# Adjacency of a graph kernel loaded through GpSimd's converting transfers instead of a staging ring with casts

**Trace summary.** One profiled execution on the slowest core, in us unless ns is written; L12 is line 12 of the kernel. 1 busy time (PEld: TensorE's weight loads), 2 busy tenths in 40 slices (PEclk: granted clock), 3 DMA queues, 4 the chain that ended last, 5 costly groups with the idle time before them and its releaser, 6 DMA issues.

```text
span 417.4 us, 7310 instructions
## 1 busy us (share of the span) xinstructions
PE 378.7 (91%) x2816; PEld 281.4 (67%) x2816; DVE 256.8 (62%) x794; ACT 142.9 (34%) x165; POOL 0.9 (0%) x8
## 2 busy tenths in 40 slices
PE   0295888798999999999999999999999999999993
PEld 0174666566768576776865575544778888888882
DVE  3777769449576676857762350112639987777775
ACT  1856456445555645556441230111401110000000
POOL 0000000000000000000000000000000000000000
PEclk9999899989999999999999999999999999999998
DMA  9999899987989979898830000000312001000000
GB/s 246 361 357 350 320 386 342 330 306 237 403 315 359 416 256 398 318 368 363 307 122 25 2 1 2 0 0 2 100 40 64 27 25 28 27 5 23 27 28 27
DMA packets 23538, 76.30 MB, mean 183 GB/s; under 512 B 1488, under 2 KB 14288, under 8 KB 15312
## 3 DMA queue, kind: packets, MB, share of 16 engines
q1 hardware_dynamic: 19280, 73.73, 48.1%
q10 hardware_dynamic: 4224, 2.10, 1.7%
HBM read 71.63 MB, written 4.19 MB: 182 GB/s over the span
## 4 chain that ended last, share of the span: by engine, by line
PE 66%; DMA 17%; DVE 12%; issue 2%; ACT 2%; SPq 1%; DVEq 0%
PE ps L557 27%; PE ps L483 20%; DMA stage<-in_adj_t 16%; PE ps L447 12%; DVE junk L636 5%; PE ps L500 4%; DMA turned<-in_wn 1%; PE ps L474 1%; DVE rows L677 1%; SPq L227 1%; PE ps L467 1%; DVE stats L653 1%; ACT a L305 1%; DVE a L642 1%; DVE rows L649 1%
## 5 line engine op out<-in xcount | busy, mean ns | idle before, releaser
L447 PE MATMUL ps<-xparts,a 128*128 128x256 f16 x1024 | 124.1, 280 | 18.2 <-ACT a L305 9.5
L447 PEld LDWEIGHTS ps<-xparts,a 128*128 128x128 fp8e4 x1024 | 101.7, 100 | 41.8 <-ACT a L305 13.7
L483 PE MATMUL ps<-a,gparts 128*128 128x512 fp8e4 x512 | 117.2, 381 | 0.0
L305 ACT ACTIVATE a<-stage 128x1536 fp8e4<-128x1536 int32 x64 | 94.7, 1481 | 61.9 <-DMA stage<-in_adj_t 61.8
L557 PE MATMUL ps<-stage,a 128*128 128x256 f16 x1024 | 112.6, 273 | 0.3 <-DVE rows L790 0.3
L557 PEld LDWEIGHTS ps<-stage,a 128*128 128x128 fp8e4 x1024 | 99.9, 98 | 12.6 <-DVE rows L790 0.6
L483 PEld LDWEIGHTS ps<-a,gparts 128*128 128x128 f16 x512 | 50.1, 98 | 56.3 <-issue 4.2
L636 DVE CUSTOM_DVE_ANT_0 junk<-stage 128x1024 bf16<-128x1024 uint32 x64 | 78.0, 1219 | 0.0
L790 DVE SCALAR_TENSOR_TENSOR rows<-ps,inv,rows 128x128 f32<-128x128 f32 x128 | 44.6, 349 | 18.1 <-PE ps L557 18.0
L642 DVE CAST a<-stage 128x512 fp8e4<-128x512 int32 x64 | 27.0, 422 | 42.0 <-DMA stage<-in_adj_t 41.6
L402 ACT ACTIVATE std<-mv,cols 128x1 f32<-128x1 f32 x32 | 9.4, 295 | 95.3 <-DVE mv L803 95.3
(11 more groups left out here) (61 smaller groups left out, 195.3 us busy)
## 6 DMA issues: line engine op xcount, KB each, us to landing
stage<-in_adj_t SPq DMA_DIRECT2D x64, 1024.0 KB, 7.0
rows<-in_x SPq DMA_DIRECT2D x4, 512.0 KB, 5.8
x_dram<-rows ACTq DMA_DIRECT2D x8, 256.0 KB, 11.8
out<-rows SPq DMA_DIRECT2D x7, 256.0 KB, 2.3
out<-rows SPq DMA_DIRECT2D x4, 64.0 KB, 1.5
w1t_sb<-in_w_t SPq DMA_DIRECT2D x1, 128.0 KB, 9.8
turned<-in_wn SPq DMA_DIRECT2D x1, 64.0 KB, 5.7
wn0t_sb<-in_wn_t SPq DMA_DIRECT2D x1, 64.0 KB, 10.1
```

The costliest lines, as they stand in the source:

```text
L305: nc.scalar.activation(a8[:, g, c * GT:c * GT + ACT_TILES, :], stage[:, n % SLOTS, 0:ACT_TILES * GW].rearrange("p (t i) -> p t i", t=ACT_T ...
L447: mm = pe.matmul(sums1[:, t, :], a8[:, s, j, t * P:(t + 1) * P], xparts[:, j, :], start=(j == 0 and t % 2 == 0), stop=(j == TILES - 1), sk ...
L483: mm = pe.matmul(ps[:, acc_bank(g), :], gparts[:, j, part * D:(part + 1) * D], a8[:, g, j, :], start=(first and j == jg * GT and part == 0 ...
```

**Timings so far.**

- median of 3 runs: 415.06 us (414.97 to 417.71)
- span of the profiled execution: 417.4 us
- TensorE busy (PE): 378.7 us, 91%
- VectorE busy (DVE): 256.8 us, 62%
- ScalarE busy (ACT): 142.9 us, 34%
- GpSimd busy (POOL): 0.9 us
- chain that ended last: PE 66%, DMA 17% (15.5% adjacency chunks), DVE 12%
- adjacency transfers: 64 of 1 MB, median 7.0 us from issue to landing
- read from HBM: 71.63 MB

**Task.**

```python
def reference(x, adj, w_self_0, w_neigh_0, w_self_1, w_neigh_1):   # x 4096x128 f32, adj 4096x4096 int32 of 0 and 1
    a = adj.astype(x.dtype)
    x = layernorm(x + (x + a @ x))
    def layer(h, w_self, w_neigh):
        return relu(h @ w_self.T + (a @ h) @ w_neigh.T)
    h = layer(layer(x, w_self_0, w_neigh_0), w_self_1, w_neigh_1)
    return layernorm(x + h)
```

**Change tried.** The staging ring, both casts and SyncE's loop go away. GpSimd issues one transfer per chunk, with int32 as source and fp8 as destination, straight into `a8`; none waits for a buffer, and only the first waits, for the second quarter of x. Each chunk has a semaphore of its own, which TensorE waits for. In place of the maximum over int32 words, VectorE ORs the fp8 bytes of each chunk as 32-bit words into one accumulator, a group later than the chunk is used; for the last group these eight ORs stand behind the last split of the first layer's rows. Two buffers that shared memory with the ring (`g1parts`, the second hidden tile) get memory of their own.

```diff
-            for n in range(SLOTS):
-                sp.dma_start(stage[:, n, :], adj_t[n]).then_inc(adj_in[n], 16)
...
-            with sp.Fori(0, rounds) as r:
-                for k in range(SLOTS):
-
-                    sp.wait_ge(cast_act, r * SLOTS + (k + 1))
-                    sp.wait_ge(cast_dve, r * SLOTS + (k + 1))
-                    sp.wait_ge(checked, r * SLOTS + (k + 1))
-                    sp.dma_start(stage[:, k, :], adj_t[bass.ds(r * SLOTS + (SLOTS + k), 1)].rearrange("o p c -> p (o c)")
-                                 ).then_inc(adj_in[k], 16)
...
+            pool.wait_ge(x_in[X_AHEAD - 1], 16)
+            for n in range(NCHUNK):
+                pool.dma_start(a8_chunks[:, n, :], adj_t[n]).then_inc(adj_in[n], 16)
...
-                nc.scalar.activation(a8[:, g, c * GT:c * GT + ACT_TILES, :],
-                                     stage[:, n % SLOTS, 0:ACT_TILES * GW].rearrange("p (t i) -> p t i", t=ACT_TILES),
-                                     ACT.Copy, saturate=False).then_inc(cast_act, 1)
...
-                pe.wait_ge(cast_act, s * CHUNKS + c + 1)
-                pe.wait_ge(cast_dve, s * CHUNKS + c + 1)
+                pe.wait_ge(adj_in[s * CHUNKS + c], 16)
...
-            def check_range(n):
-
-                dve.wait_ge(adj_in[n % SLOTS], 16 * (n // SLOTS + 1))
+            def check_binary(n):
+
+                dve.wait_ge(adj_in[n], 16)
+                words = a8_chunks[:, n, :].bitcast(U32)
                 if n:
                     dve.wait_ge(checked, n)
-                v = stage[:, n % SLOTS, :].bitcast(U32)
-                nc.vector.tensor_tensor_reduce(junk[:], v[:, 0:CW // 2], v[:, CW // 2:CW], 1.0, 0.0, ALU.add, ALU.max,
-                                               widest[:, n:n + 1]).then_inc(checked, 1)
-
-            def cast(n):
-                g, c = divmod(n, CHUNKS)
-                dve.wait_ge(adj_in[n % SLOTS], 16 * (n // SLOTS + 1))
-                nc.vector.tensor_copy(a8[:, g, c * GT + ACT_TILES, :], stage[:, n % SLOTS, ACT_TILES * GW:CW],
-                                      saturate=False).then_inc(cast_dve, 1)
+                nc.vector.tensor_tensor(seen[:], words if n == 0 else seen[:], words, ALU.bitwise_or).then_inc(checked, 1)
...
-                    n = s * CHUNKS + c
-                    if n >= EARLY:
-                        cast(n)
-                        check_range(n)
+                    if s:
+                        check_binary((s - 1) * CHUNKS + c)
...
             split_g0_lo(GROUPS - 1)
+            for c in range(CHUNKS):
+                check_binary(LAST * CHUNKS + c)
...
-            nc.vector.tensor_reduce(bound[:, 4:5], widest[:], AX.X, ALU.max).then_inc(peaks_ready, 1)
+            link(nc.vector.tensor_scalar(seen[:], seen[:], BINARY_SHIFT, BINARY_MASK,
+                                         ALU.logical_shift_right, ALU.bitwise_and))
+            link(nc.vector.tensor_reduce(seen_most[:], seen[:], AX.X, ALU.max))
+            nc.vector.tensor_scalar(bound[:, 4:5], seen_most[:], 0.0, None, ALU.is_gt).then_inc(peaks_ready, 1)
```

More of the change, by code:

```diff
@@ L44 @@
 NCHUNK = GROUPS * CHUNKS
-SLOTS = 3
 HELD = 5
-EARLY = 2
-ACT_TILES = 3
+X_AHEAD = 2
 EPS = 1e-5
-F8_EXACT = 16.0
 C_STATS, C_STD, C_NORM, C_TURN, C_COPY, C_SMALL, C_SPLIT, C_SELF, C_COPY_RT = 0, 1, 1, 2, 3, 4, 5, 6, 7
@@ L59 @@
 EXP_ONE = 1 << 23
+BINARY_SHIFT, BINARY_MASK = 6, 0x03030303
 def held_schedule():
@@ L92, in graph_layers @@
         a8 = sb("a8", [P, GROUPS, TILES, GW], F8)
-        stage = sb("stage", [P, SLOTS, CW], I32)
+        g1parts = sb("g1parts", [P, TILES, 2 * D], F16)
+        gen_stage = g1parts[:].rearrange("p t d -> p (t d)").bitcast(I32)[:, 0:CW]
         xparts = sb("xparts", [P, TILES, 2 * D], F16)
@@ L97, in graph_layers @@
         turned = sb("turned", [P, GW], F32)
-        junk = sb("junk", [P, CW // 2], BF16)
+        turned_b = sb("turned_b", [P, GW], F32)
         wn0t_sb = sb("wn0t_sb", [P, D], F32)
@@ L121, in graph_layers @@
         rstd = sb("rstd", [P, GT], F32)
-        widest = sb("widest", [P, NCHUNK], F32)
+        seen = sb("seen", [P, CW // 4], U32)
+        seen_most = sb("seen_most", [P, 1], F32)
         general = sb("general", [1, 1], I32)
@@ L134, in graph_layers @@
         g1 = xparts[:].bitcast(F32)
-        hidden_t = (turned[:], junk[:].bitcast(F32))
-        g1parts = stage[:].rearrange("p s c -> p (s c)").bitcast(F16)[:, 0:TILES * 2 * D].rearrange(
-            "p (t d) -> p t d", t=TILES)
+        hidden_t = (turned[:], turned_b[:])
+        a8_chunks = a8[:].rearrange("p g t i -> p (g t i)").rearrange("p (n c) -> p n c", n=NCHUNK)
         x_in = [sem(f"x_in{q}") for q in range(4)]
@@ L142, in graph_layers @@
         w_in = sem("w_in")
-        adj_in = [sem(f"adj_in{k}") for k in range(SLOTS)]
+        adj_in = [sem(f"adj_in{n}") for n in range(NCHUNK)]
         consts_ready = sem("consts_ready")
@@ L154, in graph_layers @@
         x_lo = sem("x_lo")
-        cast_act = sem("cast_act")
-        cast_dve = sem("cast_dve")
         checked = sem("checked")
@@ L233, in _ @@
             sp.dma_start(w1t_sb[:], w1_t).then_inc(w_in, 16)
-            rounds = (NCHUNK - SLOTS) // SLOTS
-            with sp.Fori(0, rounds) as r:
-                for k in range(SLOTS):
-                    sp.wait_ge(cast_act, r * SLOTS + (k + 1))
-                    sp.wait_ge(cast_dve, r * SLOTS + (k + 1))
-                    sp.wait_ge(checked, r * SLOTS + (k + 1))
-                    sp.dma_start(stage[:, k, :], adj_t[bass.ds(r * SLOTS + (SLOTS + k), 1)].rearrange("o p c -> p (o c)")
-                                 ).then_inc(adj_in[k], 16)
[L243 to L247, removed]
             half = TILES // 2
@@ L275, in _ @@
                         sp.wait_ge(gen_cast, layer * NCHUNK)
-                    sp.dma_start(stage[:, 0, :], adj_t[0]).then_inc(gen_in, 16)
+                    sp.dma_start(gen_stage, adj_t[0]).then_inc(gen_in, 16)
                     with sp.Fori(1, NCHUNK) as n:
                         sp.wait_ge(gen_cast, n + layer * NCHUNK)
-                        sp.dma_start(stage[:, 0, :], adj_t[bass.ds(n, 1)].rearrange("o p c -> p (o c)")).then_inc(gen_in, 16)
+                        sp.dma_start(gen_stage, adj_t[bass.ds(n, 1)].rearrange("o p c -> p (o c)")).then_inc(gen_in, 16)
                 sp.wait_ge(gen_out, TILES)
@@ L299, in _ @@
             nc.scalar.activation(bound[:, 1:2], peaks[:, 15:16], ACT.Sqrt, scale=float(D)).then_inc(bound_ready, 1)
-            def cast(n):
-                act.wait_ge(adj_in[n % SLOTS], 16 * (n // SLOTS + 1))
-                g, c = divmod(n, CHUNKS)
-                nc.scalar.activation(a8[:, g, c * GT:c * GT + ACT_TILES, :],
-                                     stage[:, n % SLOTS, 0:ACT_TILES * GW].rearrange("p (t i) -> p t i", t=ACT_TILES),
-                                     ACT.Copy, saturate=False).then_inc(cast_act, 1)
             def group_std(s):
@@ L337, in split_x @@
                                      ACT.Copy, scale=scale[:, 0:1]).then_inc(x_hi, 1)
-            for n in range(EARLY):
-                cast(n)
             act.wait_ge(scale_ready, 1)
@@ L367, in relu_h1 @@
                     act.wait_ge(rt_done, GROUPS)
-                elif g == 1:
-                    act.wait_ge(checked, NCHUNK)
-                else:
+                elif g > 1:
                     act.wait_ge(g1u_done, g - 1)
@@ L391, in _ @@
             act.wait_ge(scale_ready, 2)
-            act.wait_ge(checked, NCHUNK)
-            act.wait_ge(cast_dve, NCHUNK)
             for g in range(LAST):
@@ L756, in _ @@
             dve.wait_ge(checked, NCHUNK)
-            nc.vector.tensor_reduce(bound[:, 4:5], widest[:], AX.X, ALU.max).then_inc(peaks_ready, 1)
+            link(nc.vector.tensor_scalar(seen[:], seen[:], BINARY_SHIFT, BINARY_MASK,
+                                         ALU.logical_shift_right, ALU.bitwise_and))
+            link(nc.vector.tensor_reduce(seen_most[:], seen[:], AX.X, ALU.max))
+            nc.vector.tensor_scalar(bound[:, 4:5], seen_most[:], 0.0, None, ALU.is_gt).then_inc(peaks_ready, 1)
             make_scales(2, 1, 2, extra=1).then_inc(scale_ready, 1)
-            nc.vector.tensor_scalar(general[:], brow[0:1, 1:2], F8_EXACT, None, ALU.is_gt).then_inc(general_known, 1)
-            dve.wait_ge(cast_act, NCHUNK)
+            nc.vector.tensor_scalar(general[:], brow[0:1, 1:2], 0.5, None, ALU.is_gt).then_inc(general_known, 1)
             for g in range(LAST):
@@ L831, in gen_sums @@
                             dve.wait_ge(gen_in, n * 16)
-                            nc.vector.tensor_copy(gen_a, stage[:, 0, :].rearrange("p (t i) -> p t i", t=GT)
+                            nc.vector.tensor_copy(gen_a, gen_stage.rearrange("p (t i) -> p t i", t=GT)
                                                   ).then_inc(gen_cast, 1)
```

**Predicted.** The prediction took the kernel as bound first by transfers, later by TensorE. Savings of 5 us supply, 1.5 cast and 2 start, together 8.5, with 1 us added for ORs, turned 415 into about 407 us, range 399 to 422.

**Outcome.** Change in run time: -3.6%.

The kernel after takes 401.96 us as the median (401.85 to 402.05), against 415.44 us for the kernel before (414.97 to 417.71, now four runs) in the same session: a ratio of 0.9638, 95% interval 0.9599 to 0.9677. It is faster by 13.5 us. The times of the kernel before scatter by some microseconds, those of the kernel after by 0.2 us.

The account below looks back on a forecast made before the run.

Parts of the forecast that it names:

- the term for the supply of chunks: Early pass 1: with all transfers queued, a chunk takes 2.82 instead of 3.03 us, saving 5 us over some 24 chunks.
- two stretches: Early windows where the kernel before left TensorE idle 5.5 and 4.1 us, claimed as idle time that can be had.
- The cast between landing and matmul: ScalarE's 1481 ns cast between a chunk's landing and its matmuls is removed, saving 1.5 us.
- The start: Early casts ahead of the first matmul, at 19.46 us, are removed, saving 2 us.
- The eight ORs: Added behind the last split, ahead of the sum; end 3 us late, 1 us of it counted on TensorE's path.
- The danger of slow converting transfers: Converting transfers or their descriptors slower, 4 us a chunk: about 460 us; slower by over 1% had chance 0.24.

**Why the prediction was right in its direction and range, and too small in one term.**

The prediction was 407 us with a range of 399 to 422; measured were 401.96 us, against 415.44 us before. Direction and range held; the term for the supply of chunks was mis-sized, and one effect was left out.

**The main cause of the gain.** Transfers no longer wait until other engines are done with a slot. In the kernel before, a slot was loaded again only when ScalarE's cast, VectorE's cast and its range test had all run, and from 20 to 110 us SyncE issued one chunk per 3.21 us. A transfer took 7.0 us of the 9.6 us from one issue into a slot to the next, so a slot stood landed but not reloaded for some 2.6 us, an estimate from these two figures. With the converting kernel, three chunks in flight and the next issued at a landing, a chunk came every 2.56 us and the time was 401.88 us. With the issue held back until ScalarE had run an added operation on an earlier chunk and VectorE its OR, while TensorE waited for landings alone, it was 3.0 us per chunk and 412.06 us, 10.1 us more. Some of these may be the added load of ScalarE. Where that load was there both times, as a scratch cast in TensorE's path, holding the issue back raised the time from 406.41 to 412.63 us. So the wait is worth 6 to 10 of the 13.5 us; no run had it without the load, so it is not split further.

**The conversion itself does not make the transfers faster.** Plain int32 transfers into three slots, reissued at landing, also went at 2.57 us per chunk. GpSimd as the issuer doesn't either: with its plain transfers and all the old waits the kernel took 419.85 us, against 416.47 us for before in that session. What the conversion does is make the direct landing possible, so that there is no slot to wait for. The Trainium skill, "DMA: Bandwidth & Descriptors", section "SWDGE vs HWDGE vs iDMA", says that a cast during a transfer is only to be had from GpSimd; no run here tried it on another engine.

**Where the prediction failed: the size of the supply term.** It took the busy share of the DMA engines, 91 to 95%, for the share of their capacity in use, scaled to full share, and so expected 2.82 instead of 3.03 us per chunk, worth 5 us over 24 chunks. Both figures were off. SyncE issued a chunk per 3.21 us from 20 to 110 us; the 3.03 us counted other traffic as chunks. Without the waits it was 2.56 us. Over 24 chunks that is 15.6 us by the same sum, more than the 13.2 us for which TensorE was idle in pass 1, so the idle time was the bound. The prediction looked for it in two stretches only, with 9.6 us. As for the share of the DMA engines, plain transfers reissued at landing, in a kernel without casts and with zeros in the resident copy, showed 421 GB/s at a share of 1.02, where before had 333 GB/s at 0.91 from 20 to 110 us. By the share, 333 / 0.91 = 366 GB/s would have been the limit. The Trainium skill says, in "Perfetto Trace Analysis", section "Identifying the Most-Contended Engine", that occupancy is misleading for the 16 DMA engines; the trace agrees. The Trainium skill's "DMA: Bandwidth & Descriptors", section "Bandwidth", lists 341 GB/s for a transfer of 1 MB and 425 for one of 16 MB; a stream of 1 MB transfers, three at a time, reached 421 here.

Pass 1 as a whole gained 16.3 us in the profiled pair, where 6.5 us were expected from supply and cast together. By the medians it is about 12.7 us (13.5, less 2.0 for the start, plus 1.2 for the ORs). In the traces 11.0 us of the 16.3 are idle time of TensorE (13.2 us before, 2.2 after) and 5.3 us are busy time for the same 1347 matmuls (183.7 and 178.4 us).

**The clock, put at nothing.** In the trace of before the granted clock fell to 0.50 (1.2 GHz) twice in pass 1, for some 3.4 us each; in that of after it was 1.00 throughout the pass. That is an estimated 3.4 of the 5.3 us of busy time. The prediction had the granted clock of 0.93 and 0.94 in its rows and gave it no term. Both falls came right behind stretches in which TensorE was partly idle (1.00 of the 3.4 us before the first fall busy, 0.90 of the 3.4 us before the second); no run separates the clock from the idle time.

**The cast between landing and matmul, put at 1.5 us.** With ScalarE's operation back in the path and unlimited transfers the kernel took 406.41 us, 4.5 us over the kernel after. Of this 1.1 us is the start; more comes from ScalarE's order, where casts stood behind a 4.62 us wait for a store. With transfers held back as well, having the cast in the path or not made 0.6 us (412.63 and 412.06), less than their scatter. So its price depends on what else is removed, and it is no term to be added on its own.

**The start, put at 2 us.** The first adjacency matmul moved from 19.46 to 17.47 us, 2.0 us. Right.

**The eight ORs, put at 1 us on TensorE's path.** They took 6.26 us, and TensorE idled 1.19 us for them. Right. Where the ORs ran at the landings instead, in the kernel that held the issue back, no wait of TensorE for it appears.

**The danger of slow converting transfers, at 4 us a chunk.** It didn't come: 2.56 us. By its own terms, 52 us behind the 415, the price would have been 467 us and not the stated 460.

**What stays open.** All old waits with converting transfers gave 412.63 us, 0.9908 of before, so about 3.8 us of the gain stayed. VectorE's part at a landing is one operation of 688 ns there instead of a cast of 422 and a test of 1218 ns, which is argued as the reason and not shown by a run; the first matmul, at 18.7 instead of 19.46 us, is 0.8 us of it. Nor is it shown how much of the difference with the issue held back is ScalarE's load. And a kernel with plain transfers, casts and more slots, which would show how much could be had without the conversion, wasn't tried.

**What to carry to other kernels.**

Look at what ends the wait ahead of each issue: where a ring is small, the time from a landing to the release of its slot counts in the transfer rate, even with the DMA engines shown as over 90% busy. Where a transfer can land in its final place in its final type, the ring, its waits and the engines' place in them go together. Don't read headroom from the DMA busy share; compare the time per chunk with that of a stream that only waits for landings.

**What was not expected of the hardware.**

- Three plain 1 MB transfers in flight reached 421 GB/s, and the same rate of the source held for int32 to fp8 conversion (2.56 us per 1.05 MB read, against 2.57). The deep queue of 64 was no faster, and each transfer took 71.0 us from issue to landing in it, against 7.4 us.
- A VectorE operation on 128x2 elements spanned 16.84 us while GpSimd, filling the resident copy with zeros, ran a train of 47 fills; in the kernel before it takes 170 ns. The Trainium skill, "SBUF — State Buffer", section "Who interferes with whom", says that VectorE's tensor_scalar and GpSimd can shut each other out of a shared pair of ports. The trace shows such a stall, though not that the ports caused it; and the operation stood through many fills, not one.
- GpSimd's issue of a converting transfer took 530 ns with three in flight and 800 ns with the queue full, so it was never the limit at 2.56 us per chunk.
